# Alternating the two heads' logits, key sums and query sums on VectorE in a talking-heads attention kernel

**Profile.** One profiled execution on the slowest core, in us unless ns is written; L12 is line 12 of the kernel. 1 busy time (PEld: TensorE's weight loads), 2 busy tenths in 40 slices (PEclk: granted clock), 3 DMA queues, 4 the chain that ended last, 5 costly groups with the idle time before them and its releaser, 6 DMA issues.

```text
span 687.4 us, 11778 instructions
## 1 busy us (share of the span) xinstructions
PE 609.2 (89%) x3800; PEld 457.2 (67%) x3801; DVE 492.6 (72%) x1272; ACT 341.7 (50%) x882; POOL 178.9 (26%) x291
## 2 busy tenths in 40 slices
PE   3999998899999998787988999999997785999980
PEld 1887666787787876465857777877875564655550
DVE  4354974889999999665757799999998446654333
ACT  2445628776678774210637668666772211223320
POOL 1000443333343333001523333333422002351104
PEclk9899999999999999999899999999997897699995
DMA  8200010000000000000032010000000420022314
GB/s 286 93 2 0 1 32 1 16 18 17 15 3 17 16 2 1 0 1 0 17 95 75 22 43 17 17 16 17 1 1 1 154 78 0 8 100 63 78 48 134
DMA packets 20792, 25.82 MB, mean 38 GB/s; under 512 B 3328, under 2 KB 16640, under 8 KB 20736
## 3 DMA queue, kind: packets, MB, share of 16 engines
q1 hardware_dynamic: 19200, 20.92, 10.0%
q0 software_dynamic: 1536, 4.20, 2.2%
HBM read 14.62 MB, written 6.29 MB: 30 GB/s over the span
## 4 chain that ended last, share of the span: by engine, by line
PE 77%; DVE 10%; ACT 4%; issue 3%; DMA 2%; POOL 2%; SPq 1%; POOLq 0%; DVEq 0%; ACTq 0%
PE bank L1220 22%; PE bank L1232 11%; PE bank L1212 7%; PE bank L1245 5%; PE bank L1377 4%; PE bank L1290 3%; PE bank L1295 3%; PE bank L1183 3%; PE bank L1104 2%; PE bank L1172 2%; PE bank L1393 2%; PE bank L1161 2%; PE bank L1113 2%; DVE late L910 1%; DMA rw_s<-in_router_w 1%
## 5 line engine op out<-in xcount | busy, mean ns | idle before, releaser
L1220 PEld LDWEIGHTS bank<-DG,HK 128*128 128x128 f32 x1280 | 154.9, 194 | 28.9 <-issue 21.6
L1220 PE MATMUL bank<-DG,HK 128*128 128x128 f32 x1280 | 169.3, 286 | 0.0
L910 DVE SCALAR_TENSOR_TENSOR late<-bank,W,late 128x512 f32<-128x512 f32 (+3 forms) x256 | 129.0, 546 | 16.6 <-ACT PT L648 4.9
L468 POOL TENSOR_TENSOR w1r<-W,rsum 128x4 f32<-128x4 f32 x64 | 12.9, 202 | 243.7 <-DVE rsum L887 243.7
L460 POOL TENSOR_TENSOR DG<-ident,W 128x512 f32<-128x512 f32 x64 | 72.1, 1131 | 8.2 <-DVE big L821 8.2
L626 ACT ACTIVATE bank<-HQ,W 128x128 f32<-128x128 f32 (+3 forms) x128 | 61.8, 513 | 19.1 <-PE bank L1199 19.1
L648 ACT ACTIVATE PT<-bank 128x512 f32<-128x512 f32 (+1 forms) x64 | 31.4, 490 | 79.2 <-PE bank L1232 78.5
L898 DVE SCALAR_TENSOR_TENSOR early<-big,w1r,early 128x128 f32<-128x128 f32 (+3 forms) x128 | 66.0, 557 | 1.1
L1212 PE MATMUL bank<-KCg,QCg 32*128 32x128 f32 (+3 forms) x256 | 51.7, 478 | 9.3 <-ACT Y L628 3.8
L1212 PEld LDWEIGHTS bank<-KCg,QCg 32*128 32x128 f32 x256 | 19.7, 183 | 35.2 <-issue 35.0
L639 ACT ACTIVATE big<-big,rowmin 128x128 f32<-128x128 f32 (+3 forms) x64 | 35.2, 552 | 6.9 <-DVE rowmin L877 6.9
(11 more groups left out here) (230 smaller groups left out, 1283.3 us busy)
## 6 DMA issues: line engine op xcount, KB each, us to landing
slots_in<-late SPq DMA_DIRECT2D x1, 2048.0 KB, 12.2
QCg<-QC SPq DMA_DIRECT2D x16, 128.0 KB, 2.2
KCg<-KC SPq DMA_DIRECT2D x16, 128.0 KB, 2.3
big<-in_gate_w SPq DMA_DIRECT2D x8, 256.0 KB, 3.4
big<-in_up_w SPq DMA_DIRECT2D x8, 256.0 KB, 3.8
big<-in_down_w SPq DMA_DIRECT2D x8, 256.0 KB, 4.7
DG<-slots_in POOLq DMA_DIRECT2D x16, 128.0 KB, 2.5
slots_out<-PT SPq DMA_DIRECT2D x16, 128.0 KB, 2.1
```

The source lines that it names most:

```text
L910: ins = dve.scalar_tensor_tensor(hk, bank[4 + j][:, 0:P * (TI - s)], weight(b * TI + s, 3, r, 2 * q + j), hk, ALU.mult, ALU.add)
L1220: pe.matmul(bk[:, s * P:(s + 1) * P], HK[:, r, off:off + P], DG[:, p, s, r, j, :], start=False, stop=False, skip_group_check=True)
```

**Old kernel.**

| | before |
|---|---|
| median of 3 runs (us) | 686.92 (684.42 to 686.96) |
| profiled execution: time, span (us) | 689.04, 687.4 |
| mean granted TensorE clock | 0.946 |
| TensorE busy (us, share) | 609.2, 89% |
| VectorE busy | 492.6, 72% |
| ScalarE busy | 341.7, 50% |
| GpSimd busy | 178.9, 26% |
| chain that ended last | TensorE 77%, VectorE 10%, ScalarE 4% |

**Task.**

```python
def _cross_head_proj(inputs, qw1, qw2, kw1, kw2, qdd, kdd):
    h_q = jnp.einsum('bnts,btin->btsi', inputs, qw1)      # query sums over the heads, i = 0, 1
    out = inputs + jnp.einsum('btsi,btin->bnts', h_q, qw2)
    h_k = jnp.einsum('bnts,bsin->btsi', inputs, kw1)      # key sums over the heads
    out = out + jnp.einsum('btsi,bsin->bnts', h_k, kw2)
    out = out + inputs * jnp.transpose(qdd, (0, 2, 1))[:, :, :, None]
    out = out + inputs * jnp.transpose(kdd, (0, 2, 1))[:, :, None, :]
    return out

logits = jnp.einsum('bnth,bnsh->bnts', q, k)
logits = _cross_head_proj(logits, pre_qw1, pre_qw2, pre_kw1, pre_kw2, pre_qdd, pre_kdd)
logits = jnp.where(mask, logits, jnp.finfo(jnp.float32).min)
probs = jax.nn.softmax(logits, axis=-1)
probs = _cross_head_proj(probs, post_qw1, post_qw2, post_kw1, post_kw2, post_qdd, post_kdd)
o = jnp.einsum('bnts,bnsh->bnth', probs, v)
```

**Change tried.** VectorE's three functions take the head j as an argument instead of a loop inside. A step was: logits 0, logits 1, key sums 0, key sums 1, query sums 0, query sums 1. It is now: logits 0, key sums 0, logits 1, query sums 0, key sums 1, query sums 1. The instructions, their operands and the semaphores that they wait for and count are the same; no other engine's program changes.

```diff
@@ -865,18 +865,17 @@
                 dve.wait_ge(sums_clear, b + 1)
                 dve.sem_inc(dve_step, 1)
 
-                def logits(u):
+                def logits(u, j):
 
                     t, q = at(u)
                     U = b * STEPS + u
-                    for j in range(2):
-                        dve.wait_ge(logit_mm, 2 * U + j + 1)
-                        after(dve, pt_mm, 2 * (U - 2 * TI) + j + 1)
-                        after(dve, hp_added, 2 * (U - 2 * TI) + j + 1)
-                        dve.sem_inc(dve_step, 1)
-                        dve.tensor_tensor_reduce(out=XH[q % 2][j][:, TRI[t]:TRI[t + 1]], in0=bank[u % 2 * 2 + j][:, 0:P * (t + 1)], in1=ZT[u % 2][j][:, 0:P * (t + 1)],
-                                                 scale=1.0, scalar=3e38, op0=ALU.add, op1=ALU.min,
-                                                 accum_out=rowmin[:, t, j:j + 1]).then_inc(logit_read, 1)
+                    dve.wait_ge(logit_mm, 2 * U + j + 1)
+                    after(dve, pt_mm, 2 * (U - 2 * TI) + j + 1)
+                    after(dve, hp_added, 2 * (U - 2 * TI) + j + 1)
+                    dve.sem_inc(dve_step, 1)
+                    dve.tensor_tensor_reduce(out=XH[q % 2][j][:, TRI[t]:TRI[t + 1]], in0=bank[u % 2 * 2 + j][:, 0:P * (t + 1)], in1=ZT[u % 2][j][:, 0:P * (t + 1)],
+                                             scale=1.0, scalar=3e38, op0=ALU.add, op1=ALU.min,
+                                             accum_out=rowmin[:, t, j:j + 1]).then_inc(logit_read, 1)
 
                 def sums_inverted(u):
 
@@ -886,29 +885,27 @@
                     after(dve, rd_ready, U - TI + 1)
                     dve.reciprocal(rsum[:, t, :], rowsum[:, t, :]).then_inc(rsum_ready, 1)
 
-                def query_sums(u):
+                def query_sums(u, j):
 
                     t, q = at(u)
                     U = b * STEPS + u
                     dve.wait_ge(w1r_ready, U + 1)
-                    for j in range(2):
-                        after(dve, hp_added, 2 * U + j)
-                        for r in range(R):
-                            hp = Hp[:, r, TRI[t]:TRI[t + 1]]
-                            ins = dve.scalar_tensor_tensor(hp, XH[q % 2][j][:, TRI[t]:TRI[t + 1]], w1r[:, t, r, j:j + 1], hp, ALU.mult, ALU.add)
-                        ins.then_inc(hp_added, 1)
-
-                def key_sums(u):
+                    after(dve, hp_added, 2 * U + j)
+                    for r in range(R):
+                        hp = Hp[:, r, TRI[t]:TRI[t + 1]]
+                        ins = dve.scalar_tensor_tensor(hp, XH[q % 2][j][:, TRI[t]:TRI[t + 1]], w1r[:, t, r, j:j + 1], hp, ALU.mult, ALU.add)
+                    ins.then_inc(hp_added, 1)
+
+                def key_sums(u, j):
 
                     s, q = at(u)
                     U = b * STEPS + u
-                    for j in range(2):
-                        dve.wait_ge(pt_ready, 2 * U + j + 1)
-                        after(dve, hk_added, 2 * U + j)
-                        for r in range(R):
-                            hk = Hk[:, r, TRK[s]:TRK[s + 1]]
-                            ins = dve.scalar_tensor_tensor(hk, bank[4 + j][:, 0:P * (TI - s)], weight(b * TI + s, 3, r, 2 * q + j), hk, ALU.mult, ALU.add)
-                        ins.then_inc(hk_added, 1)
+                    dve.wait_ge(pt_ready, 2 * U + j + 1)
+                    after(dve, hk_added, 2 * U + j)
+                    for r in range(R):
+                        hk = Hk[:, r, TRK[s]:TRK[s + 1]]
+                        ins = dve.scalar_tensor_tensor(hk, bank[4 + j][:, 0:P * (TI - s)], weight(b * TI + s, 3, r, 2 * q + j), hk, ALU.mult, ALU.add)
+                    ins.then_inc(hk_added, 1)
 
                 def own_outputs(g):
 
@@ -922,12 +919,15 @@
                 for u in range(STEPS + O_LAG + 1):
                     if 0 <= u - 1 < STEPS:
                         sums_inverted(u - 1)
-                    if u < STEPS:
-                        logits(u)
-                    if 0 <= u - K_LAG < STEPS:
-                        key_sums(u - K_LAG)
+                    for j in range(2):
+                        if u < STEPS:
+                            logits(u, j)
+                        if j == 1 and 0 <= u - 1 < STEPS:
+                            query_sums(u - 1, 0)
+                        if 0 <= u - K_LAG < STEPS:
+                            key_sums(u - K_LAG, j)
                     if 0 <= u - 1 < STEPS:
-                        query_sums(u - 1)
+                        query_sums(u - 1, 1)
                     if u - O_LAG >= 0 and (u - O_LAG) % (2 * TI) == 2 * TI - 1:
                         own_outputs((u - O_LAG) // (2 * TI))
```

**Effect.** New time over old: 1.020, so slower.

| | before | after |
|---|---|---|
| median of 4 runs (us) | 686.94 (684.42 to 689.84) | 698.86 (697.80 to 705.29) |
| ratio, 95% interval | | 1.020 (1.0155 to 1.0244) |
| span of the profiled execution | 687.4 | 697.9 |
| TensorE busy, 140 to 260 us | 119.50 of 120 | 115.61 of 120 |
| VectorE busy, 140 to 260 us | 110.80 | 105.76 |

The account below looks back on a forecast made before the run. The prediction took TensorE to set the pace in the head stage, with VectorE nearly full. It added 16 x 0.5 = 8 us of TensorE stalls to 686.9 us, forecasting 695 us, range 685 to 706.

Parts of the forecast that it names:

- TensorE sets the pace and a shorter VectorE gives nothing: Head stage: TensorE is busy 19.93 of 20 us, VectorE 18.75, so shortening VectorE's work is off the chain.
- The pauses between the heads' sums: VectorE's idle time between the two heads' sums, about 0.03 us twice in each of 64 steps, up to 4 us.
- the second head's logits, tied behind the first key sum: Four-tile step: second exponential starts 0.67 us later, 0.15 is slack, about 0.5 stalls TensorE, 16 times: 8 us.
- in the other three steps the delay is absorbed: Other three steps of four: VectorE is behind TensorE and copies are mostly there, so the delay should cost nothing.
- The sum: Whole kernel: 16 x 0.5 = 8 us added to 686.9 us gives 695 us.
- The way to the other side: VectorE settles later, its slack (1.25 us in 20) hides the copy wait, pauses come back: 683 us; faster by over 0.5% 0.10.

**Why the prediction had the direction and the size, but not the wait.**

**Main cause.** The new order puts the second head's key sum behind the second head's logits and the first head's query sum, and TensorE may not write the second head's next transposes before that key sum is counted. In the step with four tiles of logits, VectorE can start the first key sum only when ScalarE has copied transposes of the same step; from there key sum (0.88 us), logits (0.68), query sum (1.15) and key sum (0.87) follow one another, and TensorE stands 0.73 us at the transposes of the next step. From point to point on TensorE that is 5.31 us before and 6.17 after, 0.86 more for each pair of heads; a further 0.20 us come in the step behind. From one pair's two-tile logits to the next pair's that is 1.06 us at ten places and about 0.8 at two, 12.2 us in the traces, which is the size of the 11.9 us (686.94 to 698.86) that were timed. The clock is not the cause: it was at full speed (1.00) in the stretches compared, and 0.946 in the mean in both profiled executions. Nor is slower work in that step: a query sum over 384 elements took 0.61 us in both kernels. With the changed order in the four-tile step alone, the pair took 0.86 us more and the kernel 697.61 us, against 684.40 beside it.

**That TensorE sets the pace and a shorter VectorE gives nothing:** right. The pauses between the heads' sums are mostly gone: ahead of the query sums VectorE was idle about 0.03 us at the boundary of the heads, 2.2 us in the whole kernel, and is idle 1.0 us now. The kernel is slower all the same.

**That the second head's logits, tied behind the first key sum, delay the exponential and the products, 0.5 us once a pair:** the mechanism is real and its size was right, but it is not what TensorE meets in the changed kernel. The second exponential does start later, 1.93 us after the copies instead of 1.37. But the products end 0.4 us ahead of TensorE, as it is held longer elsewhere. With both key sums put ahead of both query sums, which takes the other wait away, this one came up: TensorE waited 0.64 us for the products, once a pair, and a pair took 0.57 us more than before the change.

**The step that failed:** the prediction followed the logits alone. It did not follow what moved between the two key sums, and who waits for the second one. The key sums free the banks that TensorE's next transposes write. With both logits first again, and only the query sum left between the key sums, TensorE lost 0.26 us there (0.46 in the whole pair); logits and query sum together make 0.86 (1.06 in the whole pair).

**That in the other three steps the delay is absorbed:** wrong for the step with one tile. There the first query sum is 512 wide and stands ahead of the second key sum. In the changed kernel that costs 0.20 us a pair. With the order of before in the four-tile step alone, TensorE was no longer late on arrival, and met it in full: 0.84 us a pair, 693.60 us. The delay is there because that query sum takes 2.22 us beside GpSimd's work, and 1.41 apart from it: in the last pair of a batch, where GpSimd has no diagonals of logits to make for a next pair, it took 1.41, and TensorE did not stand there in either kernel. So what the prediction left out here is what runs beside the moved instruction. In the step with three tiles VectorE did wait for a copy, 1.07 and 0.59 us in two such steps, and TensorE lost nothing by it, as was forecast.

**The sum:** 8 us were forecast from 0.5 us in each of 16 pairs; 1.06 us a pair, at ten of the places between pairs, and 11.9 us in all were measured. The term was half its size, since the wait that ended last was another, and 16 were too many: in the first pair of a batch no key sums run beside the logits, and it took no longer than before. That the forecast of 695 us came within 4 us of 698.86 is in part luck, as it prices a wait that TensorE does not meet in the changed kernel, and too large a count made up for part of too small a term.

**The way to the other side,** in which the wait for the copy would vanish in VectorE's slack: it did not. VectorE's idle time ahead of key sums rose from 16.6 to 43.6 us. It was busy 110.80 of 120 us and is 105.76: it stands waiting for more of the time, and what it waits in the four-tile step is passed on to TensorE by the second key sum.

**What stays open.** With both key sums ahead of both query sums the kernel took 697.28 us, 12.9 over the one before. The traces of the two are 10.4 us apart: 6.8 us between the pairs, 3.3 at the end of the first batch, where TensorE's clock was granted at 1.2 GHz for 13.6 us instead of 3.4, and 0.3 elsewhere. The other 2.5 us lie between executions, as the profiled one of the kernel before took 689.04 us, 4.6 above its median of 684.40, and that of the other order 2.1 above its own. How much of the 3.3 us is the clock's, and whether the order makes the clock fall for longer, was not separated: the mean clock was 0.942 to 0.947 in four executions of that order, and 0.946 to 0.956 in seven of the kernel before.

**What to carry to other kernels.**

For each piece of work that a reordering moves, list who waits for it, and take the one with the least room, not the one that comes to mind first: here the second key sum freed a bank for TensorE, and a query sum that nobody waits for soon was put ahead of it. Alternating two chains on an engine that takes its instructions in order makes each piece of one wait for the other's inputs. And look at what another engine does in the place to which an instruction moves. Waits on one path hide one another: taking away the longest shows the next (1.06 us a pair became 0.57 or 0.84), so price them in one walk along the chain and not one by one.

**What the runs showed of the hardware.**

A query sum over 512 elements took 0.74 us alone, but up to 1.56 us while GpSimd made its diagonals; a key sum of that size kept its 0.74 in both cases. In the trace of the changed kernel, 46 of the 64 wide query sums lie apart from GpSimd's work (or touch it for under 0.04 us) and take 0.741 us in the mean, 18 overlap it and take 1.38; of the wide key sums 24 overlap it, and take 0.739. These are the wide query sums of the two heads of one step, with GpSimd's diagonals beside the first (timeline of the changed kernel):

```profile
213.03 1.04 POOL L460 TENSOR_TENSOR DG<-ident,W 128x512 f32<-128x512 f32 x1
213.06 2.23 DVE L896 SCALAR_TENSOR_TENSOR early<-X,w1r,early 128x512 f32<-128x512 f32 x2
...
215.73 1.40 DVE L896 SCALAR_TENSOR_TENSOR early<-late,w1r,early 128x512 f32<-128x512 f32 x2
```

A query sum reads both its tensors from SBUF, a key sum reads one from PSUM, and GpSimd reads the two inputs of its diagonals from SBUF. The Trainium skill, on the page "SBUF — State Buffer", section "Who interferes with whom", says that a VectorE instruction with two SBUF inputs contends with a GpSimd instruction that reads SBUF, as its second input comes through the read interface that they share. The trace agrees: 1.38 us against 0.741.

It bears on this case. Before the change the first head's two wide query sums of a steady step took 1.40 to 1.50 us; the new order puts them where GpSimd makes its diagonals, and they take 2.22 or 2.23, 0.8 more, ahead of the one-tile step's second key sum. In the last pair of a batch GpSimd makes no such diagonals in that step. There the wide query sums and, behind them on TensorE, the 16 matmul records of the transposes take (changed kernel, a row of the timeline and one of the chain; a pair before, the same 16 took 2.04 us):

```profile
257.37 1.41 DVE L896 SCALAR_TENSOR_TENSOR early<-X,w1r,early 128x512 f32<-128x512 f32 x2
259.27 1.84 PE bank L1232 x16
```

and the same in the kernel with the order of before in the four-tile step alone, where a pair before TensorE stood 0.57 us between the two heads' transposes:

```profile
256.53 1.41 DVE L896 SCALAR_TENSOR_TENSOR early<-X,w1r,early 128x512 f32<-128x512 f32 x2
257.80 1.87 PE bank L1231 x16
```

So the waits behind the one-tile step come with GpSimd's work beside the query sum, and go with it. An order or a time of GpSimd's work that keeps the two apart was not tried.
